# Two relational layers and their fallback put into one block, in a graph and mixture network on one core

**Profiler page.** The page is one execution under the profiler, slowest core; times in us unless marked ns, Lnnn a source line. Parts: engine busy times, 40 slices in busy tenths (PEclk is TensorE's granted clock), DMA queues, the critical chain, the costliest instruction groups (busy, mean ns, idle before and its releaser), DMA issues. The chain is left out here.

```text
span 2083.7 us, 35588 instructions
## 1 busy us (share of the span) xinstructions
PE 1785.2 (86%) x10587; PEld 1547.0 (74%) x10587; DVE 1299.5 (62%) x3415; ACT 869.0 (42%) x1936; POOL 885.3 (42%) x860
## 2 busy tenths in 40 slices
PE   3888999977898989938999994899898846999997
PEld 2777778866787878827888883687787746888886
DVE  5666767725667667554666664556455665777775
ACT  3555646515455545301333332455354421333332
POOL 5777777737777777502433331300000001333332
PEclk9999999987899999957999997899999956999999
DMA  5888889867888888767363423477576493424272
GB/s 180 294 295 298 295 286 312 296 236 227 291 287 289 292 272 288 245 243 296 82 187 60 116 39 88 139 250 246 201 250 208 132 353 147 123 42 134 38 227 27
DMA packets 216066, 432.86 MB, mean 208 GB/s; under 512 B 26036, under 2 KB 125216, under 8 KB 209696
## 3 DMA queue, kind: packets, MB, share of 16 engines
q1 hardware_dynamic: 165176, 320.83, 43.1%
q0 software_dynamic: 48096, 106.74, 20.3%
q10 hardware_dynamic: 2568, 2.56, 0.4%
HBM read 256.77 MB, written 113.77 MB: 178 GB/s over the span
## 5 line engine op out<-in xcount | busy, mean ns | idle before, releaser
L1524 PEld LDWEIGHTS ps<-slots,rows 128*128 128x128 f32 x2504 | 372.9, 210 | 149.5 <-issue 74.9
L1524 PE MATMUL ps<-slots,rows 128*128 128x96 f32 x2504 | 399.2, 293 | 90.9 <-DMA rows<-tab_h,gidx_node 32.1
L1392 DVE TENSOR_TENSOR sums<-sums,ps 128x192 f32 x626 | 220.2, 352 | 250.3 <-PE ps L1524 217.5
L1556 PE MATMUL ps<-fixed,sums 128*128 128x256 f32 x1280 | 368.5, 411 | 1.5 <-DVE sums L1397 1.5
L1189 POOL DMA_INDIRECT rows<-tab_h,gidx_node x311 | 304.8, 980 | 100.5 <-issue 87.5
L1189 POOL DMA_INDIRECT rows<-tab_x,gidx_node x305 | 298.5, 979 | 95.8 <-issue 86.5
L2479 ACT ACTIVATE x_all<-ps 128x512 f32<-128x512 f32 x188 | 113.3, 602 | 449.1 <-PE ps L2378 449.1
L2359 PE MATMUL ps<-ring,halves 128*128 x1128 | 287.2, 404 | 3.6 <-DVE halves L2429 3.6
L2392 PE MATMUL ps<-ring,halves 128*128 x752 | 281.2, 408 | 4.0 <-DVE halves L2434 4.0
L2009 PE MATMUL ps<-node_rows,blocks 128*128 128x512 f32 (+1 forms) x1200 | 258.6, 366 | 0.3 <-ACT blocks L1891 0.3
L1556 PEld LDWEIGHTS ps<-fixed,sums 128*128 128x128 f32 x1280 | 234.0, 205 | 20.5 <-DVE sums L1397 1.8
(11 more groups left out here) (253 smaller groups left out, 2699.9 us busy)
## 6 DMA issues: line engine op xcount, KB each, us to landing
split_weights<-fixed SPq DMA_DIRECT2D x176, 256.0 KB
sums<-fixed SPq DMA_DIRECT2D x80, 560.0 KB, 5.1
ring<-split_weights SPq DMA_DIRECT2D x8, 4096.0 KB, 16.6
ring<-split_weights SPq DMA_DIRECT2D x16, 2048.0 KB, 8.6
slots<-tab_counts SPq DMA_DIRECT2D x40, 640.0 KB, 4.1
fixed<-in_ffn_units SPq DMA_DIRECT2D x88, 256.0 KB, 3.8
split_weights<-weight_pieces SPq DMA_DIRECT2D x80, 256.0 KB, 2.5
fixed<-fixed SPq DMA_DIRECT2D x19, 700.0 KB, 7.2
```

Source lines behind the costliest of these rows:

```text
L1392: v.tensor_tensor(to, to, sums_bank(t).rearrange("p (s w) -> p s w", w=WIN), ALU.add).then_inc(added, 1)
L1524: last = t_.matmul(sums_bank(t)[:, k * SLOTW:(k + 1) * SLOTW], rows[:, s * D + k * P:s * D + (k + 1) * P], self.onehots[:, h * SLOTW:(h + ...
L1556: last = t_.matmul(to, lhs, weights[:, at:at + D], start=(n == 0), stop=(n == PRODUCTS - 1))
```

**Starting point.**

- median of 3 runs: 2090.53 us (2087.43 to 2092.16)
- profiled execution, its own time and its span: 2085.44 us, 2083.7 us
- TensorE busy: 1785.2 us, 86%
- VectorE busy: 1299.5 us, 62%
- ScalarE busy: 869.0 us, 42%
- GpSimd busy: 885.3 us, 42%
- mean granted clock of TensorE: 0.907

**Reference program.**

```python
def _rgcn_layer(x, W, self_w, b, src, dst, edge_type, num_nodes):
    xW = jnp.einsum('ni,rio->rno', x, W)
    msg = xW[edge_type, src]
    agg = jax.ops.segment_sum(msg, dst, num_segments=num_nodes)
    return agg + x @ self_w + b
...
h = _rgcn_layer(x, W1, self_w1, b1, src, dst, edge_type, N_NODES)
h = jax.nn.relu(h)
out = _rgcn_layer(h, W2, self_w2, b2, src, dst, edge_type, N_NODES)
...
x = x + _L0_gnn_ref(_layernorm(x, axis=-1), ...)
x = x + _L0_ffn_ref(_layernorm(x, axis=-1)[None], ...)[0]
```

**Change tried.** The two layers and the general path behind them become one block. The program of each engine runs layer one, then layer two, then one branch that holds both halves of the general path. The layers use the two sets of semaphores. In place of the block end, each engine waits at the start of layer two for the final counts of layer one that it depends on; SyncE alone waits there for all transfers of layer one. Inside the branch, engines meet by two new semaphores. The two gathers of layer two that were issued at the end of layer one are issued at its own start, behind the same two waits. Most of the diff is indentation, left out here.

```diff
-AHEAD = (8, 2)
+AHEAD = (8, 0)
...
-            for layer in range(2):
-                self.relational_layer(layer)
-            self.relational_again()
+            self.relational_layers()
...
-    def relational_layer(self, layer):
+    def relational_layer(self, layer, sem, left=None):
...
+        def gpsimd(pool):
+            if left:
+                pool.wait_ge(left.summed, ETILES)
+                pool.wait_ge(left.h_stored, 16 * TILES)
+            for t in range(AHEAD[layer], ETILES):
...
-                if first:
-                    pool.wait_ge(summed, ETILES)
-                    pool.wait_ge(h_stored, 16 * TILES)
-                    for t in range(AHEAD[1]):
-                        s = (t + TURN) % RINGROWS
-                        nc.gpsimd.indirect_dma_start(rows[:, s * D:(s + 1) * D], None, self.tab_h,
-                                                     bass.IndirectOffsetOnAxis(ap=gidx[:, t:t + 1], axis=0)).then_inc(gathered[s], 16)
...
+        def landed(sp):
+            for s in range(COUNTS):
+                if clears[s]:
+                    sp.wait_ge(counts_cleared[s], 16 * clears[s])
...
+        def scalar(act):
...
+            if left:
+                act.wait_ge(left.summed, ETILES)
+                act.wait_ge(left.out_full, TILES)
+                for k in range(2):
+                    act.wait_ge(left.strip_stored[k], 16 * left.strips[k])
+                    act.wait_ge(left.piece_stored[k], 32 * (left.pieces // 2))
...
+        def vector(dve):
...
+            if left:
+                dve.wait_ge(left.h_done, TILES)
+                dve.wait_ge(left.count_full, left.products)
+                for k in range(SUMS):
+                    dve.wait_ge(left.cleared[k], 16 * KD * len(range(k, TILES, SUMS)))
+                for k in range(COUNTS):
+                    dve.wait_ge(left.counts_cleared[k], 16 * left.clears[k])
+            else:
                 v.tensor_copy(places, self.iota[:, 0:PAIRS]).then_inc(places_ready, 1)
                 dve.wait_ge(places_ready, 1)
...
+        def tensor(pe):
...
+            if left:
+                pe.wait_ge(left.added, ETILES)
+                pe.wait_ge(left.count_added, left.products)
+                pe.wait_ge(left.out_taken, TILES)
+                pe.wait_ge(left.misc_out, left.uses)
+                pe.wait_ge(left.h_done, TILES)
+                pe.wait_ge(left.fetched, 16 * left.fetches)
...
+    def arrive(self, eng, times):
+
+        eng.drain()
+        eng.sem_inc(self.arrived, 1)
+        eng.wait_ge(self.go_on, times)
+        eng.drain()
...
+    def relational_layers(self):
...
         with self.stage_block() as (block, sem):
...
+            first, left = self.relational_layer(0, sem)
+            second, _ = self.relational_layer(1, names_of(1), left)
+            again, again_next = self.relational_again(names_of(0), names_of(1))
...
+                first.sync(sp)
+                first.freed(sp)
+                second.sync(sp)
                 with self.when(sp, False):
...
+                    second.freed(sp)
+                    self.gather_all(sp, 1)
...
+                with self.when(sp, True):
+                    second.freed(sp)
+                sp.sem_clear(range(sets[0][0].num, sets[0][-1].num + 1))
...
             @block.tensor
             def _(pe):
+                first.tensor(pe)
+                second.tensor(pe)
                 with self.when(pe, False):
-                    layout.tensor(pe)
-                    first.tensor(pe)
-                    gather.tensor(pe)
+                    self.arrive(pe, 1)
+                    again.tensor(pe)
+                    self.arrive(pe, 2)
+                    again_next.tensor(pe)
+                    self.arrive(pe, 3)
```

More of the change, by code:

```diff
@@ L108 @@
 FIXED = COUNTWORK + ZEROS + PAIRS // 2 + 4 * PIECE + 2 * D + 2 * ATS
-SET = 50
+SET = 49
 Programs = namedtuple("Programs", "vector gpsimd tensor scalar sync freed")
+Left = namedtuple("Left", "summed added out_full out_taken h_done h_stored misc_out uses count_full count_added products "
+                          "cleared counts_cleared clears strip_stored strips piece_stored pieces fetched fetches")
 def closed(b):
@@ L209, in __init__ @@
         self.sets = [[ctx.enter_context(nc.semaphore(f"set{k}_{n}")) for n in range(SET)] for k in range(2)]
+        self.arrived, self.go_on = (ctx.enter_context(nc.semaphore(n)) for n in ("arrived", "go_on"))
         self.turn = 0
@@ new lines, in relational_layer @@
+        hot_ready, squared, summed, added, merged, out_full, out_taken, h_done, h_stored = sem(
+            "hot_ready", "squared", "summed", "added", "merged", "out_full", "out_taken", "h_done", "h_stored")
+        half_used = sem("half_used")
+        misc_full, misc_out, places_ready, src_hot, pair_hot, count_full, count_added, strip_merged, strip_turned = sem(
+            "misc_full", "misc_out", "places_ready", "src_hot", "pair_hot", "count_full", "count_added", "strip_merged", "strip_turned")
@@ new lines, in relational_layer @@
+        piece_high_done, piece_low_done, fetched, kept, link = sem("piece_high_done", "piece_low_done", "fetched", "kept", "link")
+        variance, row_rooted, rows_ready, padding_stored, weights_in = sem("variance", "row_rooted", "rows_ready", "padding_stored", "weights_in")
+        piece_in, piece_stored, strip_stored, rows_stored = ([sem(f"{n}{s}") for s in range(2)] for n in (
+            "piece_in", "piece_stored", "strip_stored", "rows_stored"))
+        cleared = [sem(f"cleared{s}") for s in range(SUMS)]
@@ new lines, in relational_layer @@
+        counts_cleared = [sem(f"counts_cleared{s}") for s in range(COUNTS)]
+        clears = [sum(b % COUNTS == s for b in strips_cleared) + (first and STRIPS_FIRST % COUNTS == s) for s in range(COUNTS)]
+        fetches = KD + 1
+        def gpsimd(pool):
[3 more added lines that the diff above has]
+            for t in range(AHEAD[layer], ETILES):
+                s = (t + TURN) % RINGROWS
+                if t >= RINGROWS and t % GROUP == 0:
+                    pool.wait_ge(summed, t - RINGROWS + GROUP)
+                nc.gpsimd.indirect_dma_start(rows[:, s * D:(s + 1) * D], None, table,
+                                             bass.IndirectOffsetOnAxis(ap=gidx[:, t:t + 1], axis=0)).then_inc(gathered[s], 16)
@@ new lines, in landed @@
+        def landed(sp):
+            for s in range(COUNTS):
+                if clears[s]:
+                    sp.wait_ge(counts_cleared[s], 16 * clears[s])
+            for s in range(2):
+                sp.wait_ge(piece_stored[s], 32 * (pieces // 2))
+                sp.wait_ge(strip_stored[s], 16 * len(strips_here[s::2]))
+            for s in range(SUMS):
+                sp.wait_ge(cleared[s], 16 * KD * len(range(s, TILES, SUMS)))
+            if first:
+                sp.wait_ge(h_stored, 16 * TILES)
+                sp.wait_ge(fetched, 16 * fetches)
+            else:
+                sp.wait_ge(padding_stored, 16)
+                sp.wait_ge(kept, 16)
+                for s in range(2):
+                    sp.wait_ge(rows_stored[s], 32 * (TILES // 2))
@@ new lines, in scalar, with onehots, high_piece, take @@
+        def scalar(act):
+            def onehots(g):
+                tiles = range(g * GROUP, min((g + 1) * GROUP, ETILES))
+                if g >= HOTS:
+                    act.wait_ge(summed, (g - HOTS + 1) * GROUP)
+                h = g % HOTS
+                to = self.onehots[:, h * GROUP * SLOTW:(h * GROUP + len(tiles)) * SLOTW]
+                for j, t in enumerate(tiles):
+                    last = nc.scalar.activation(to[:, j * SLOTW:(j + 1) * SLOTW], self.iota[:, 0:SLOTW], ACT.Square, scale=-1.0,
+                                                bias=self.rel[:, t:t + 1])
+                last.then_inc(squared, 1)
+                act.wait_ge(squared, g + 1)
+                nc.scalar.activation(to, to, ACT.Relu, scale=-1.0, bias=1.0).then_inc(hot_ready, 1)
+            def high_piece(n):
+                act.wait_ge(piece_in[n % 2], 16 * (n // 2 + 1))
+                if n >= 2:
+                    act.wait_ge(piece_stored[n % 2], 32 * (n // 2))
+                nc.scalar.activation(piece_high[n % 2].bitcast(F32R), piece_raw[n % 2], ACT.Copy).then_inc(piece_high_done, 1)
+            def take(what, b):
+                to, of = {"self": (self.self_turned[b % 2], psM[:, 0:D]), "turned": (self.hT[b % 2][:, :], psM[:, 0:D]),
+                          "gate": (self.logits(0)[:, b * E:(b + 1) * E], psM[:, 0:E]),
+                          "degree": (self.degree[:, b:b + 1], psM[:, 0:1])}[what]
+                act.wait_ge(misc_full, nth[what, b] + 1)
+                nc.scalar.activation(to, of, ACT.Copy).then_inc(misc_out, 1)
+            def turn_strip(b, k):
+                n = b - strips_here[0]
+                if k == 0:
+                    strip_done(act, b)
+                if k == 0 and n:
```

(299 more changed lines are left out.)

607 lines of the change are left out of this document (174 added, 433 removed).

**Effect.** The kernel now needs 0.64% less time.

The changed kernel takes 2075.88 us in the median of 6 runs (2074.39 to 2080.48). The kernel before, run beside it, takes 2088.98 us (2086.16 to 2092.78). The ratio is 0.9936, with a 95% interval of 0.9922 to 0.9950, so 13.1 us less. The predicted 2078 us lies 2 us off, inside the range.

The account below looks back on a forecast made before the run. The prediction took two stage ends and what follows each as setting the time, with layer two at GpSimd's pace: 5.6 + 6.9 = 12.5 us less, 2090.5 - 12.5 = 2078 us, range 2070 to 2085 us.

Parts of the forecast that it names:

- GpSimd's third gather comes 5.6 us earlier: Between the layers: without the block end, GpSimd issues layer two's third gather at about 463.9 instead of 469.48 us.
- The layer moves with GpSimd, and the one-hots are off the path: Layer two runs at GpSimd's pace, 1.25 us a gather; one-hots start about ten microseconds earlier, off the path.
- A rival by which earlier one-hots bring the gain: Between the layers, expected of the late one-hots run: if earlier one-hots and sums gained, 5 to 13 us more; no chance given.
- The store of x's copy moves up by as much as the one-hots, about ten microseconds: Between the layers: this store comes about ten microseconds earlier and still shares the DMA engines with the first gathers.
- the sum: The predicted total saving: 5.6 us between the layers plus 6.9 us behind layer two, 12.5 us.
- The block end between the layers shows what a block end costs: Behind layer two: 5.9 us on GpSimd, less its own issue, plus the branch: 5.5 us stay of 12.37, 6.9 saved.
- About one microsecond for a branch: Behind layer two: the one branch per engine that stays was put at about one microsecond within the 5.5 us.
- The term: Behind layer two, from ScalarE's last copy to the routing: 6.9 us less, from 12.37 to an estimated 5.5 us.
- A lower clock gives it back: TensorE granted one per cent less over 1785 us busy: 18 us back, about 2096 us; slower by over 0.2%: chance 0.03.

**Why the prediction was right in its time, and wrong in what a block end costs.**

The measured gain of 13.1 us (2088.98 to 2075.88 us) has two causes. The block end between the layers held back GpSimd, whose gathers pace layer two: 5.6 us by the trace, 4.6 us in the median when that block end alone was put back (2080.51 us). And behind layer two each skip of the general path (the flag loaded, the code jumped over) stalled the engines; one skip less and two block ends less took the gap from ScalarE's last copy of layer two to the routing from 12.37 to 4.03 us, 7.5 us in the median when the general path alone was put back into two blocks, each with its branch (2083.42 us).

- *GpSimd's third gather comes 5.6 us earlier.* Right: from 10.79 to 5.15 us behind the last store of h, 5.64 us.
- *The layer moves with GpSimd, and the one-hots are off the path.* Borne out in the main. From its third to its last gather GpSimd took 398.0 us before, 396.2 us after and 397.2 us with the block end put back, so an earlier third gather moves the rest. With the one-hots 16.7 us later and the first sum 11.8 us later, but the gathers where they were, the kernel took 2078.26 us, at the same ratio to before (0.9934) as the changed kernel (0.9936). A rival by which earlier one-hots bring the gain would have cost 5 us or more; the median moved by 2.4 us, and the intervals of about 4 us to either side do not exclude that a part of the gain came so.
- *The store of x's copy moves up by as much as the one-hots, about ten microseconds.* It moved by less: from 10.30 to 5.63 us behind the last store of h (458.69 to 468.99, 459.44 to 465.07). Nothing in the sum rests on it.
- *The block end between the layers shows what a block end costs, 5.9 us on GpSimd less its own issue, so with about one microsecond for the branch what stays behind layer two costs 5.5 us, and 6.9 are saved.* This step failed. It puts a block end at some 4.5 us. Two blocks more, empty but for one count per engine, lengthened the gap by 1.12 us, 0.56 us for a block end. The block end between the layers is dear because GpSimd's drain there comes late and is long: it lasted 7.0 us and ended 5.05 us behind the end of its last gather (462.60 + 0.95 to 468.6), and all engines went on only then. With no gathers issued ahead, but the wait for h still in front, the drain still took 4.87 us. At the end of layer two in the changed kernel GpSimd's drain is over at 866.6 us, 25 us ahead of the last copy, so a block end is cheap there.
- *About one microsecond for a branch.* Too low by far, and no row stood behind it. With the branch left out and the block end kept, the gap was 0.28 us instead of 4.03: 3.75 us for a flag and a skip. Before the change, two skips and three block ends took 12.37 us; taking 3 x 0.56 us away leaves about 5.3 us for each. By the rows, each engine loaded the flag there only behind the common block end, so that the slowest jump counted in full, while in the one block VectorE is at its jump at 888.6 us, 3 us ahead of the last copy, and TensorE at 891.4. The term came out at 8.34 us by the trace instead of 6.9.
- *A lower clock gives it back.* Not seen: the mean granted clock is 0.906 after 0.907, and in layer two's window 0.92 after 0.91.

The two wrong prices nearly cancelled, which is luck: for what stays behind layer two the prediction had about 4.5 + 1 = 5.5 us, and the runs show 0.28 + 3.75 = 4.03 us. A block end was taken about eight times too dear, a skip four to five times too cheap.

The rows point to a fetch of code as what a skip costs, though no run changed only the length of what is skipped. In the gap the kernel before moved 18 packets on the two instruction queues and no other data, the changed kernel 4, and the kernel without the branch none. The Trainium skill, page "Runtime: NRT & Kernel Launch", section "Instruction fetch mechanics", says that code is fetched ahead in sequence only, and that a taken branch whose target is not in the engine's small instruction memory waits for a fetch. The trace agrees: the jump takes 3.6 to 4.5 us on TensorE. The Trainium skill, page "Advanced Engine Details and Errata", section "Control Flow Timing", gives a compare-and-branch about 108 ns; here the records of the other engines are 41 to 72 ns, while TensorE's is 3.6 us and more, which seems to hold the fetch. Where the two differ, the measured rows decide.

**What to carry to other kernels.**

Price a block end from one of its own kind: see in the sequencers' rows which engine's drain or jump is the last, and what it had done just before. A block end is dear where GpSimd, having gathered, reaches its drain about when the other engines are done, as between the layers, and nearly free where GpSimd's drain is over before they are, as at the end of layer two. A general path that is skipped cost 3.75 us and more per skip here, however cheap its flag; so put all that is skipped behind one branch, reached early by the engines that are done early. Two wrong prices can make a right sum, and leaving out one of the two parts tells them apart.

**What the runs showed of the hardware that was not expected.**

- With nothing queued any more, GpSimd's first drain behind indirect transfers took 4.7 to 4.9 us, even with no gather issued for some 25 us before it (4.87 us between the layers, with the block end put back and no gathers ahead). In the changed kernel it took 4.72 us also at the ends of both mixtures (from 1267.1 and from 2069.5 us), some 2 us behind the end of the last scatter, and the second of these closes the kernel, whose span is 2074.5 us. Where gathers are still queued when the drain begins, it ends about as long behind the last of them: 5.05 us between the layers before, 4.8 us (861.77 to 866.6) at the end of layer two after the change. At the block ends behind layer two, with nothing gathered since the drain before, it took 0.04 to 0.30 us. What it does in that time stays open.
- A jump over the general path cost 3.6 to 4.5 us on TensorE and 2.5 to 4.7 us on VectorE, GpSimd and SyncE until the next instruction. ScalarE, which alone has no part in the gathers of that path and so less to skip, needed under 0.5 us for its two jumps in the kernel before (899.9 to 900.4 and 905.4 to 905.8); its one jump in the changed kernel, over both parts, cost 3.0 us (892.3 to 895.4). That the length of the code decides is argued, not tested.
